# Key and value weights of self-attention in one transfer of whole rows, in a decoder layer on eight cores

### What does this kernel compute?

```python
def _L0_attn_ref(x, Wq, Wk, Wv, Wo):          # 32 heads of 16, 8 key/value heads
    q = (x @ Wq).reshape(b, t, N_HEADS, HEAD_DIM).transpose(0, 2, 1, 3)
    k = (x @ Wk).reshape(b, t, N_KV, HEAD_DIM).transpose(0, 2, 1, 3)
    v = (x @ Wv).reshape(b, t, N_KV, HEAD_DIM).transpose(0, 2, 1, 3)
    q, k = _apply_rope(q, cos, sin), _apply_rope(k, cos, sin)
    scores = einsum('bhqd,bhkd->bhqk', q, repeat(k, 4)) / sqrt(HEAD_DIM)
...
    return ctx.transpose(0, 2, 1, 3).reshape(b, t, D_OUT) @ Wo

x = _layernorm(x + _L0_attn_ref(x, ...))
x = _layernorm(x + _L0_xattn_ref(x, ctx_4096, ...))     # 32 query heads of 128, 4 key/value heads
x = _layernorm(x + _L0_ffn_ref(x, ...))
```

### What was edited?

`wkv` is fetched by one transfer of all 256 columns of each of the four row chunks (a partition's 4 KB lie together) where two transfers of 128 columns each (pieces of 512 bytes) stood. The one transfer stands in the place of the key columns; both `project_k` and `project_v` wait for its semaphore, and SyncE waits for it before it issues the context.

```diff
-        wk_in, wv_in = sem("wk_in"), sem("wv_in")
+        wkv_in = sem("wkv_in")
...
             query_weights(0, 1)
-            sp.dma_start(wkv[:, :, 0:KD], sa_wkv[:, :, 0:KD]).then_inc(wk_in, 16)
+            sp.dma_start(wkv[:], sa_wkv).then_inc(wkv_in, 16)
 
             sp.wait_ge(wq_in[0], 16)
             query_weights(1, 0)
             sp.wait_ge(wq_in[1], 16)
             query_weights(1, 1)
-            sp.wait_ge(wk_in, 16)
-            sp.dma_start(wkv[:, :, KD:2 * KD], sa_wkv[:, :, KD:2 * KD]).then_inc(wv_in, 16)
+            sp.wait_ge(wkv_in, 16)
             sp.dma_start(cx_raw[:], context).then_inc(cx_in, 16)
...
             def project_k():
-                pe.wait_ge(wk_in, 16)
+                pe.wait_ge(wkv_in, 16)
...
             def project_v():
 
-                pe.wait_ge(wv_in, 16)
+                pe.wait_ge(wkv_in, 16)
```

### What does the profiler show before the change?

The page is one execution under the profiler, slowest core; times in us unless marked ns, Lnnn a source line. Parts: engine busy times, 40 slices in busy tenths (PEclk is TensorE's granted clock), DMA queues, the critical chain, the costliest instruction groups (busy, mean ns, idle before and its releaser), DMA issues.

```text
span 135.6 us, 2518 instructions; the slowest of 8 cores (133.2 to 135.6 us)
## 1 busy us (share of the span) xinstructions
PE 128.7 (95%) x844; PEld 105.0 (77%) x844; DVE 86.3 (64%) x211; ACT 95.5 (70%) x236; POOL 105.5 (78%) x109
## 2 busy tenths in 40 slices
PE   7898999999999999999999999999999999999950
PEld 1485866766878889898898899889998889874740
DVE  0007689874522457778767867788897878727852
ACT  4002597895799899999789788899987643424472
POOL 7000699579999999999999999999999999950000
PEclk9999999999999999999999999999999999999999
DMA  4867999999845754744653663674565100000002
GB/s 62 232 183 209 265 297 199 380 312 334 309 160 193 293 176 152 293 174 169 278 205 133 283 237 116 271 247 131 244 251 156 71 0 0 0 0 5 0 0 77
DMA packets 5682, 24.06 MB, mean 177 GB/s; under 512 B 675, under 2 KB 1955, under 8 KB 3366
## 3 DMA queue, kind: packets, MB, share of 16 engines
q1 hardware_dynamic: 5382, 23.75, 52.8%
q10 hardware_dynamic: 288, 0.15, 0.4%
HBM read 23.64 MB, written 0.26 MB: 176 GB/s over the span
## 4 chain that ended last, share of the span: by engine, by line
PE 91%; DMA 3%; DVE 2%; ACT 1%; issue 0%; DVEq 0%; ACTq 0%
PE bank L405 58%; PE bank L396 13%; DMA xt<-in_xt 3%; PE bank L427 3%; PE bank L505 3%; PE bank L540 3%; PE bank L772 3%; PE bank L483 2%; PE bank L451 2%; PE bank L420 1%; PE bank L472 1%; PE bank L758 1%; PE bank L762 1%; PE bank L444 1%; PE bank L776 1%; ACT y_centred L986 1%
## 5 line engine op out<-in xcount | busy, mean ns | idle before, releaser
L367 POOL TENSOR_TENSOR wl<-raw,wh 128x512 fp32r<-128x512 f32 x72 | 90.3, 1356 | 1.2 <-ACT wh L789 0.8
L789 ACT ACTIVATE wh<-raw 128x512 fp32r<-128x512 f32 x66 | 36.6, 635 | 0.5 <-PE bank L405 0.5
L789 ACT ACTIVATE xpth<-bank 128x512 fp32r<-128x512 f32 x16 | 9.6, 602 | 11.6 <-PE bank L396 11.6
L405 PE MATMUL bank<-wh,xtl 128*128 128x512 f32 x40 | 17.0, 426 | 0.0
L405 PE MATMUL bank<-wh,xth 128*128 128x512 f32 x40 | 15.8, 394 | 0.0
L405 PE MATMUL bank<-wl,xth 128*128 128x512 f32 x40 | 15.7, 393 | 0.0
L881 ACT ACTIVATE bank<-bank,xmax 128x256 f32<-128x256 f32 x32 | 14.4, 452 | 0.0
L1144 DVE TENSOR_SCALAR xp<-bank,xsum 128x256 f32<-128x256 f32 x32 | 14.0, 480 | 0.6
L1004 DVE TENSOR_TENSOR xptl<-bank,xpth 128x512 fp32r<-128x512 f32 x16 | 11.0, 687 | 3.7 <-ACT xpth L789 3.7
L1135 DVE TENSOR_REDUCE xmax<-bank 128x2 f32<-128x512 f32 x16 | 11.0, 685 | 3.7 <-PE bank L405 3.7
L405 PE MATMUL bank<-wl,xoh 128*128 128x512 f32 x32 | 13.0, 405 | 0.0
(11 more groups left out here) (157 smaller groups left out, 289.6 us busy)
## 6 DMA issues: line engine op xcount, KB each, us to landing
raw<-in_stream SPq DMA_DIRECT2D x17, 1024.0 KB, 5.3
raw<-in_stream SPq DMA_DIRECT2D x4, 512.0 KB, 11.3
wq<-in_wq SPq DMA_DIRECT2D x4, 256.0 KB, 4.4
wo<-in_wo SPq DMA_DIRECT2D x1, 1024.0 KB, 10.9
raw<-in_lora SPq DMA_DIRECT2D x1, 528.0 KB, 3.8
wkv<-in_wkv SPq DMA_DIRECT2D x2, 256.0 KB, 5.2
xt<-in_xt SPq DMA_DIRECT2D x1, 256.0 KB, 4.7
cx_raw<-in_context SPq DMA_DIRECT2D x1, 256.0 KB, 5.7
```

Of the source, the lines that this page charges most:

```text
L367: pool.tensor_tensor(piece(wl, n, j), piece(raw, n, j), piece(wh, n, j).bitcast(F32), ALU.subtract).then_inc(w_split, 1)
L405: mm = pe.matmul(o, l, r, start=(first and i == 0), stop=(last and i == len(ops) - 1), skip_group_check=True)
L789: return act.activation(o, i, ACT.Copy, scale=scale)
```

### What were the times without the change?

| what | value |
|---|---|
| time, median of 3 | 136.08 us (136.08 to 136.26) |
| time of the profiled execution | 137.35 us |
| its span on the slowest core, core 1 | 135.6 us |
| spans of cores 0 to 7 | 133.5, 135.6, 134.2, 134.4, 133.8, 133.2, 134.8, 133.8 us |
| PE busy, POOL busy | 128.7 us (95%), 105.5 us (78%) |
| TensorE clock granted, by core | 0.993 to 1.000 |
| share of PE in the chain that ended last | 91% (DMA 3%: `xt`) |
| waits of PE, core 1 | 0.6 us for `xt` (PEld 1.5), 0.6 us for the rotated queries (PEld 1.0) |
| waits of PE, core 5 | 1.0 us for the key columns of `wkv` |
| waits of PE, core 2 | 1.2 us for a piece of `wq` |
| `wkv` x2, 256 KB each, issue to landing, core 1 | 4.4, 5.2, 6.1 us (min, median, max) |
| POOL idle before its first work on the context | 11.3 us |

### What happened to the run time?

Slower: a run takes 0.52% more time than it did.

The changed kernel took 136.90 us in the median of 17 runs, the kernel before 136.12 us beside it. The ratio is 1.0052 with a 95% interval of [1.0033, 1.0072]: slower by half a per cent, about 0.7 us. The ratio leaves out executions in a slower state of the chip, so it is not exactly the quotient of the two medians.

A forecast was written before the change was run, and what follows sets the result against it. The prediction took TensorE on the slowest core, its chain beginning with the landing of xt, to set the time. It summed 136.08 + 0 + 0 us, plus a few hundredths for the rival, to 136.15 us, range 135.5 to 136.9 us.

The forecast's parts named there:

- The slack: At TensorE's load of the key weights on the slowest core: landed by 8.19 us, loaded at 9.85 us, about 1.7 us spare.
- The landing: Merged weight transfer ahead of the key projection: expected between 7.6 and 8.6 us, before 9.85 us, so 0 us on the path.
- The context: Context transfer after the weights: GpSimd should start some 0.6 us before 14.54 us; nothing waits for it, so 0 us.
- The rival: Transfers at the start: long weight rows push xt or wq by up to about 0.7 us, to 136.8 us; slower 0.32.
- a term of 0 us: Key projection's wait for the merged weights: they land before TensorE needs them, adding 0 us to the path.

### Why the kernel became slower, and where the prediction went wrong

**The cause.** The key weights had been 256 KB in a transfer of their own; now the key projection waits for 512 KB, of which it uses half. In the changed kernel these weights landed at 9.09 us in the mean of the eight cores, from 8.5 to 10.1 us, in place of 7.87 us. TensorE waited for them on six of eight cores, up to 1.8 us, and on the other two the weight load waited alone, 0.5 us; in the kernel before one had waited, 1.0 us, and on two more the weight load alone, 0.4 us. In the changed kernel the load of the key weights began 0.04 to 0.05 us after their landing on all eight cores. Three runs carry this. With the old 512-byte pieces kept, but both halves fetched early and both waited for, the kernel took 1.0071 [1.0034, 1.0109] of the time before, as much as the change with its 1.0052 [1.0033, 1.0072]. With the very same transfers and the key projection waiting for the keys alone, it took 1.0020 [0.9994, 1.0047], and the projection started at 8.14 us in the mean in place of 9.30 us, earlier on every core. With 256 KB more in the one transfer the landing moved by another 1.05 us, and the ratio was 1.0196 [1.0136, 1.0256], in part because cores that had waited so long were then granted half the clock. The changed kernel lost nothing that way: in the 16 executions that its ratio uses no core had a mean granted clock below 0.990.

**The slack, the step that failed first.** The prediction said that the key weights would be needed at 9.85 us and so had about 1.7 us to spare. That was true of the slowest core of one execution, core 1. On the other seven cores their load began between 7.7 and 8.3 us, and they had landed between 7.6 and 8.2 us: slack of 0 to 0.6 us, and on five of the seven the load began 0.04 to 0.05 us after the landing. Two things had made core 1 late. Its `xt` landed at 5.43 us, where core 4 had it at 4.94 us. And its first matmuls ran at the lower of TensorE's two clocks, 1.2 GHz, until 9.33 us, where the others had left it between 3.6 and 6.7 us: eight matmuls on `xt` took 2.08 us against 1.16 us on core 4, the eight query matmuls 2.88 us against 1.89 us. (The clock column prints 1.00 here because the trace has no clock entry for this core before 9.33 us; the length of the matmuls shows the clock: a query matmul took 634 ns there, as it did in the kernel with 768 KB where 0.50 was on record, and 379 ns from 9.4 us on.) By these lengths the low clock made 1.9 us of the lateness, an estimate; without it the weights would have been needed at about 8.0 us, before they landed at 8.18 us. So this slack came from a low clock and not from early weights. Which core is slowest changes from one execution to the next (core 1 in the profile before, core 5 after), so a delay on any of them can set the time. The prediction even quoted core 5, which waited 1.0 us for these weights, and set it aside since that core was the fastest. In the changed kernel's profile core 5 waited 1.8 us and was the slowest.

**The landing, the term that was mis-sized.** It was put at 7.6 to 8.6 us; it came at 8.5 to 10.1 us. The prediction read a stretch with 137 GB/s as the price of 512-byte pieces and 267 GB/s as the rate of longer rows, so that twice the bytes would take about as long. That reading was wrong: in the slow stretch, from 7.00 to 8.20 us, 2 KB packets took 260 ns each and filled five sixths of the engines' busy time, and the 512-byte packets took 27 ns each. The changed kernel, without any 512-byte piece of these weights, shows the same stretch on its slowest core at 111 GB/s and 0.55 busy. With the row length alone changed, from 512 bytes to 2 KB at equal bytes and waits, the keys landed at 7.55 us against 7.87 us: a gain of 0.3 us at most, as two kernels with the same transfers differed by as much, and the time was 0.9990 [0.9968, 1.0013] of before. The Trainium skill, on its page "DMA: Bandwidth & Descriptors", section "Specifications", puts the least transfer for line rate at 512 bytes. That agrees with the small gain measured here, and by it the short pieces had little to give back. From 256 KB in 2 KB rows (7.55 us) to 512 KB in 4 KB rows (9.09 us) the landing moved by 1.5 us, which is 256 KB / 1.5 us = about 170 GB/s, an estimate of the rate that a core got for the added bytes at this point, while the next query weights were under way beside them. At that rate, and not at 267 GB/s, the added 256 KB had to be priced.

**The context.** It was to be issued some 0.6 us earlier, since one issue and 256 KB went from ahead of it. It was issued 0.6 us later in the mean (9.1 us against 8.5 us), because its issue waits for the larger transfer. It still landed at 13.3 us in the mean in both kernels, and GpSimd started at 13.4 us against 13.3 us, not 0.6 us earlier. That the context's issue would not matter agrees with the runs: with it issued at 9.0 us in the mean, but the key projection waiting for the keys alone, the time was 1.0020 [0.9994, 1.0047] of before.

**The rival.** The strongest way to slower was that long rows would push `xt` or the query weights by up to 0.7 us, to 136.8 us. The side and the time came out so, but not by this mechanism. `xt` was not pushed: it landed at 3.91 us in the mean against 4.22 us. The second piece of the query weights did land later, 6.94 us against 5.97 us, and three cores waited 1.1 to 1.4 us for it, against one with 1.2 us before. But with longer rows at unchanged bytes it landed nearly as late, 6.73 us, three cores waited for it, and the time did not rise. In the changed kernel TensorE began to load the key weights right at their landing on all eight cores, so every wait for the query weights was covered by the wait behind it.

**Why 1.2 us of landing are only 0.7 us of time.** The landing slipped by 1.2 us in the mean, the key projection by 0.8 us (8.32 to 9.14 us), as the slack of core 1 and what little others had was used up, and the value projection by 0.4 us (14.06 to 14.47 us). When the keys come in time, TensorE waits behind the key projection for the rotated queries, 0.3 to 0.6 us; when it is late, that wait shrinks or is gone. From the value projection to its end a core took 120.1 us in the mean before (119.6 to 120.6 us) and 119.9 us in the changed kernel (119.6 to 121.0 us), so nothing further is lost there in the mean. How 0.4 us in the mean of one execution become 0.7 us of time is not shown in full. The time is that of the slowest of eight cores, and it can move more than the mean: with short pieces and both halves waited for, the mean span of a core rose by 0.7 us over the executions measured, that of the slowest by 1.1 us.

The forecast range of 135.5 to 136.9 us reached just to the measured median; its centre, 136.15 us, rested on a term of 0 us that measured 0.7 us. That the range held was luck: its upper end had been drawn for the rival, and the loss came from the wait that the prediction had put at nothing.

**What stays open.** The landings are means of eight cores in one execution of each kernel. The two kernels with short pieces and both halves fetched early have the same transfers in the same order, and still the second query piece landed at 6.60 us in one and 6.25 us in the other, both halves at 9.25 and 8.95 us; differences of 0.3 us between kernels are not clear of that. Fetching the value weights early, apart from any wait for them, may cost something of its own: the two kernels that do only that came out at 1.0020 [0.9994, 1.0047] and 1.0013 [0.9987, 1.0040], from which no cost can be told apart from none. What the later query weights cost by themselves wasn't isolated. The slowest core of the changed kernel's profile also lost 1.03 us at 27.4 us, before a matmul, with no releaser shown. Such a gap stands at about the same place on single cores of the kernel before (0.2 and 0.5 us) and of the one with longer rows alone (0.5 and 1.3 us), so it isn't put down to the change.

### What carries over to other kernels?

Before two transfers are merged, ask who waits for the first one: a merged transfer lands when its last byte does, and here the first user paid 1.2 us of landing for bytes it didn't need until 5 us later. If longer rows are wanted, store the halves apart so that each transfer keeps its own semaphore, and expect little from going from 512 bytes to 2 KB (0.3 us at most on 256 KB here). Read slack on all cores, not on the slowest of one execution: the smallest slack is the one that a delay uses up. Where a core is late, look at the length of its matmuls too: slack that comes from a low clock may be gone in the next execution. And before a low rate is put down to a kind of packet, count which packets filled the engines' time.

### What did the runs show of the hardware?

A wait of TensorE can cost twice. In the kernel with 768 KB in one transfer, three cores had waited 3.1 to 3.2 us in all for query and key weights ahead of the key projection; after that the granted clock was 0.50, 1.2 GHz, for more than 3 us before it was 1.00, 2.4 GHz, again. Eight matmuls took 1.85 us on one of them against 1.16 us on a core at 1.00, and the step from key to value projection took 6.5 to 6.6 us against 5.2 us. The other five cores had waited 1.8 to 2.6 us in all and kept 1.00. In the changed kernel no core lost its clock there: 1.00 from 8 to 16 us on all eight. The Trainium skill, page "TensorE: Matmul & The Clock Gate", section "Part 1: The HAM clock gate (the "warmup" mystery)", describes this gate, 1.2 GHz when idle and 2.4 GHz when busy; the trace agrees in the longer matmuls and in the clock rows.

When a core's clock first rises differs by microseconds from core to core in one execution. In the kernel before it rose at 3.6 to 6.7 us on seven cores and at 9.33 us on the eighth, which was the slowest; its matmuls of 128 x 256 took 634 ns each until then, against 379 ns on the others.

Transfers of one queue seem not to wait simply for one another. The second piece of `wq`, issued before `wkv`, landed later by 1.0 us in the mean once the transfer behind it was 512 KB in long rows, and by 0.8 us with 256 KB in 2 KB rows behind it. These are means of eight cores in one execution of each kernel, and two kernels with the same transfers differed by 0.35 us in it.
